# K turned by VectorE and DMA instead of TensorE, and its products with V moved, in a fused attention and feed-forward layer

## What was changed

K is turned without TensorE. VectorE transposes its 32x32 blocks (four instructions for each tile, placed in the U groups), SyncE stores the tile to a DRAM scratch, and four loads bring it back with the blocks in their places on the partitions. The transposes on TensorE and the copies on ScalarE go. The narrow products of a pass are issued ahead of the last of the seven products of up 0 (first tile) and of gate 1 (second tile), with a different order of K's columns, and VectorE adds them after up 0 and within gate 1. In the second pass SyncE's load of q stands later.

```diff
--- before.py
+++ after.py
@@ -58,6 +58,7 @@
             return nc.dram_tensor(name, shape, F32).ap()
 
         q_dram = scratch("q_dram", (NT, P, NK, TILE))
+        turn_dram = scratch("turn_dram", (2 * NT, P // DH, P, TILE))
         u_dram = scratch("u_dram", (NT, P, NK, TILE))
         y_dram = scratch("y_dram", (NT, P, NK, TILE))
         g_dram = scratch("g_dram", (2, P, NK, TILE))
@@ -175,8 +176,9 @@
         k_shut = sem("k_shut")
         k_exp = sem("k_exp")
         k_done = sem("k_done")
-        knat_ready = sem("knat_ready")
-        knat_done = sem("knat_done")
+        k_turned = sem("k_turned")
+        k_turn_stored = sem("k_turn_stored")
+        k_turn_loaded = [sem(f"k_turn_loaded{t}") for t in range(NT)]
         kv_ready = sem("kv_ready")
         kv_added = sem("kv_added")
         u_done = sem("u_done")
@@ -363,9 +365,6 @@
         def up(p, c):
             return gate(p, c) + 1
 
-        def nat_bank(t, b):
-            return 4 + (b + t % 2) % 4
-
         def kv_bank(t):
             return 4 + t % 2
 
@@ -508,6 +507,22 @@
                     sp.dma_start(u_dram[2 * p + j][:, 2 * g_:2 * g_ + 2, :], (hb, g)[g_][:, j::2, :])\
                       .then_inc(u_stored[g_], 16)
 
+            def turn_store(n, region, stored):
+                sp.dma_start(turn_dram[n].rearrange("g p x -> p g x"), region).then_inc(stored, 16)
+
+            def turn_load(n, region, loaded):
+                for g_ in range(P // DH):
+                    own = slice(g_ * DH, (g_ + 1) * DH)
+                    sp.dma_start(region[own, :, :], turn_dram[n][g_].rearrange("(g p) x -> p g x", p=DH)).then_inc(loaded, 16)
+
+            def turn_store_k(t):
+                sp.wait_ge(k_turned, NK * (t + 1))
+                turn_store(t, knat_home(t), k_turn_stored)
+
+            def turn_load_k(t):
+                sp.wait_ge(k_turn_stored, 16 * (t + 1))
+                turn_load(t, knat_home(t), k_turn_loaded[t])
+
             def store_rows(i):
 
                 sp.wait_ge(ln_shift, NB * i)
@@ -555,10 +570,14 @@
                 next_weights(gate(p, 0))
                 store_q(p)
                 store_u(p, 0)
+                turn_store_k(2 * p)
                 next_weights(up(p, 0))
+                turn_load_k(2 * p)
                 store_u(p, 1)
+                turn_store_k(2 * p + 1)
                 if p == 0:
                     next_weights(gate(0, 1))
+                    turn_load_k(1)
                 for c in range(NCP):
                     if p == 0 and c >= 1:
                         if c in (3, 5):
@@ -586,6 +605,8 @@
                         load_wd(0)
                     elif c < NCP - 1:
                         next_weights(gate(1, c + 1))
+                        if c == 0:
+                            turn_load_k(NT - 1)
                     if p == 1 and c >= 1:
                         load_wd_second(c - 1)
                         load_wd(c)
@@ -598,13 +619,6 @@
                         load_x_spread(3)
                         for j in range(2):
                             sp.dma_start(half_of(ra, j), xT[:, :, (2 + j) * TILE:(3 + j) * TILE]).then_inc(xt_ready[j], 16)
-                    if p == 1 and c == 0:
-
-                        sp.wait_ge(kv_added, 1 + NT)
-                        for j in range(2):
-                            sp.wait_ge(q_stored[j], 32)
-                            sp.wait_ge(u_stored[j], 64)
-                        sp.dma_start(half_of(ra, 0), q_dram[0]).then_inc(q_loaded, 16)
                     s = c // 2
                     if p == 1 and c % 2 == 0 and 2 <= c <= 6:
 
@@ -614,6 +628,7 @@
                         sp.wait_ge(w_split, splits(v_ring(1), 5))
                         sp.dma_start(raw[:, :, :], w_o).then_inc(wo_loaded, 16)
                     if p == 1 and c == 1:
+                        sp.wait_ge(kv_added, 1 + NT)
                         sp.dma_start(half_of(ra, 1), u_dram[0]).then_inc(u_loaded, 16)
                     if p == 1 and c % 2 == 1 and c >= 3:
 
@@ -625,6 +640,13 @@
                                      y_dram[0][:, 2:4, :].rearrange("p a n -> p (a n)")).then_inc(y_loaded[0], 16)
                     if p == 1 and c < NCP - 1:
                         load_ops(up(p, c + 1))
+                    if p == 1 and c == 0:
+
+                        sp.wait_ge(kv_added, NT)
+                        for j in range(2):
+                            sp.wait_ge(q_stored[j], 32)
+                            sp.wait_ge(u_stored[j], 64)
+                        sp.dma_start(half_of(ra, 0), q_dram[0]).then_inc(q_loaded, 16)
                     if p == 1 and c % 2 == 0 and 2 <= c <= 6:
 
                         sp.wait_ge(y_done, NK * s)
@@ -1031,16 +1053,6 @@
                 in_place(BLOCK_21, c21_done)
                 in_place(BLOCK_12, c12_done)
 
-            def k_nats(t):
-                if t == 0:
-                    act.wait_ge(x_split, 2 * NB)
-                    act.wait_ge(t_split, 4)
-                if t == 2:
-                    act.wait_ge(g_stored, 32)
-                for b in range(NB):
-                    act.wait_ge(knat_ready, NB * t + b + 1)
-                    act.activation(knat_home(t)[:, b, :], bank[nat_bank(t, b)][:, :], ACT.Copy).then_inc(knat_done, 1)
-
             def gate_silus(gamma):
                 def in_place(i, done):
                     act.wait_ge(done, gamma + 1)
@@ -1116,7 +1128,6 @@
                 u_silus(p, 0)
                 if p == 0:
                     v_silus(0, range(0, NB))
-                k_nats(2 * p)
                 snapshot(group(p, U0 + 1))
                 if p == 0:
                     v_silus(1, range(0, 2))
@@ -1124,7 +1135,6 @@
                 u_silus(p, 1)
                 if p == 0:
                     v_silus(1, range(2, NB))
-                k_nats(2 * p + 1)
                 snapshot(gate(p, 0))
                 weight_his(up(p, 0))
                 down_his(NCP * p)
@@ -1376,8 +1386,19 @@
                 gamma = group(p, U0 + j)
                 home = (hb, g)[j]
                 c22(gamma, home[:, BLOCK_22, :])
+                k_turn(2 * p + j, range(0, 1))
                 c21(gamma, home[:, BLOCK_21, :])
+                k_turn(2 * p + j, range(1, 2))
                 c12(gamma, home[:, BLOCK_12, :])
+                k_turn(2 * p + j, range(2, NK))
+
+            def k_turn(t, which):
+                dve.wait_ge(k_done, 8 * (t // 2 + 1))
+                if t >= 2:
+                    dve.wait_ge(g_stored, 32)
+                for m in which:
+                    dve.transpose(knat_home(t)[:, :, m * P:(m + 1) * P].rearrange("p g (b n) -> p g b n", b=NB),
+                                  half_of(rb, t % 2)[:, m, :].rearrange("p (b g n) -> p g b n", b=NB, n=DH)).then_inc(k_turned, 1)
 
             def gate_blocks(gamma, meanwhile=None):
                 if gamma % NG == GATE0:
@@ -1565,12 +1586,11 @@
                 u_blocks(p, 0)
                 u_sums(group(p, U0 + 1))
                 u_blocks(p, 1)
-                kv_add(2 * p)
                 u_sums(gate(p, 0))
                 gate_blocks(gate(p, 0))
-                kv_add(2 * p + 1)
                 u_sums(up(p, 0))
                 up_blocks(NCP * p, up(p, 0))
+                kv_add(2 * p)
                 for c in range(1, NCP):
                     C = NCP * p + c
                     u_sums(gate(p, c))
@@ -1580,7 +1600,7 @@
                         z_blocks(c // 2 - 1, range(0, 2))
                         gate_blocks(gate(p, c), lambda: z_blocks(c // 2 - 1, range(2, NB)))
                     else:
-                        gate_blocks(gate(p, c))
+                        gate_blocks(gate(p, c), (lambda: kv_add(2 * p + 1)) if c == 1 else None)
                     if by_seven(C - 1):
                         f_add_seven(C - 1, 0)
                         u_sums(up(p, c))
@@ -1724,7 +1744,7 @@
                                    first and k == 0, k == 1, not first)
                 done.then_inc(prod_done, 1)
 
-            def run_group(gamma, meanwhile=None):
+            def run_group(gamma, meanwhile=None, at_sixth=None):
                 pe.wait_ge(c11_done, gamma)
                 if gamma == 0:
                     pe.wait_ge(t_sum_dve, 2)
@@ -1742,33 +1762,23 @@
                 one_product(gamma, 4, BA, A12, 4, False)
                 pe.wait_ge(u3_done, gamma + 1)
                 one_product(gamma, 5, BD, A22, 5, False)
+                if at_sixth:
+                    at_sixth()
                 pe.wait_ge(c22_done, gamma + 1)
                 one_product(gamma, 6, BC, S4, 6, False)
 
-            def transpose_k(t):
-                pe.wait_ge(k_done, 8 * (t // 2 + 1))
+            def accumulate_kv(t):
+                pe.wait_ge(k_turn_loaded[t], 16 * (P // DH))
+                pe.wait_ge(v_done, NB * (t + 1))
                 if t == 0:
                     pe.wait_ge(v_biased, 2 * NB)
                 elif t == 2:
```

(23 more changed lines are left out.)

## What the kernel has to compute

```python
xn = layernorm(x)                          # x: (1, 2048, 512)
q = k = xn @ Wqk + bqk                     # q and k are the same product
v = silu(xn @ Wv + bv)
u = silu(xn @ Wu + bu)
q, k = elu(heads(q)), elu(heads(k))        # (1, 16, 2048, 32)
kv  = einsum('bhnd,bhne->bhde', k, heads(v))   # 32 x 32 for each head, summed over tokens
out = einsum('bhnd,bhde->bhne', q, kv)
s = (u * layernorm(out, ln_g, ln_b)) @ Wo + bo
g = silu((silu(xn @ w_gate.T) * (xn @ w_up.T)) @ w_down.T)
x = x + s * g
```

## Baseline

| | |
|---|---|
| time, median of 3 runs | 691.43 us (690.96 to 694.25) |
| the profiled execution, time | 692.08 us |
| its span in the trace | 690.3 us |
| TensorE (PE) busy | 680.4 us, 99% |
| VectorE (DVE) busy | 489.8 us, 71% |
| ScalarE (ACT) busy | 277.6 us, 40% |
| GpSimd (POOL) busy | 333.5 us, 48% |
| granted TensorE clock | full, in all of 40 slices |
| moved by DMA | 163.25 MB, 236 GB/s mean |

### Its profile

One profiled execution on the slowest core, in us unless ns is written; L12 is line 12 of the kernel. 1 busy time (PEld: TensorE's weight loads), 2 busy tenths in 40 slices (PEclk: granted clock), 3 DMA queues, 4 the chain that ended last, 5 costly groups with the idle time before them and its releaser, 6 DMA issues.

```text
span 690.3 us, 10369 instructions
## 1 busy us (share of the span) xinstructions
PE 680.4 (99%) x3624; PEld 563.6 (82%) x3624; DVE 489.8 (71%) x751; ACT 277.6 (40%) x477; POOL 333.5 (48%) x310
## 2 busy tenths in 40 slices
PE   8999999999999999999999999999999999999997
PEld 7778788888887788888888878888888888888886
DVE  6795365667579568778554366878797788969884
ACT  4578744345243434345455422225042313341340
POOL 4568679696778959782000004224050404134542
PEclk9999999999999999999999999999999999999999
DMA  6159987997848667460688865649595965724683
GB/s 233 57 208 349 355 290 259 310 397 268 306 134 295 233 227 270 176 221 33 214 305 290 295 231 161 232 149 359 155 318 174 373 213 177 259 78 147 250 315 143
DMA packets 99027, 163.25 MB, mean 236 GB/s; under 512 B 9888, under 2 KB 47008, under 8 KB 96160
## 3 DMA queue, kind: packets, MB, share of 16 engines
q1 hardware_dynamic: 98976, 162.58, 67.7%
HBM read 94.12 MB, written 68.43 MB: 235 GB/s over the span
## 4 chain that ended last, share of the span: by engine, by line
PE 89%; DVE 8%; issue 2%; DMA 1%; ACT 1%; SPq 0%; POOL 0%; DVEq 0%; ACTq 0%; POOLq 0%
PE bank L1637 28%; PE bank L1639 28%; PE bank L1638 28%; PE bank L1841 2%; PE bank L1850 1%; PE bank L1771 1%; PE bank L1760 1%; DMA raw<-in_w_v 1%; DVE stats L1176 1%; DVE f L1508 1%; DVE hb L1351 1%; DVE hb L1410 1%; DVE xt_lo L1276 1%; DVE ra L1228 0%; DVE xt_lo L1531 0%
## 5 line engine op out<-in xcount | busy, mean ns | idle before, releaser
L1637 PE MATMUL bank<-xt_hi,wop_hi 128*128 128x512 f32 x352 | 138.0, 392 | 1.3 <-DVE u L1334 1.1
L1639 PE MATMUL bank<-xt_hi,wop_lo 128*128 128x512 f32 x352 | 137.0, 389 | 0.0
L1638 PE MATMUL bank<-xt_lo,wop_hi 128*128 128x512 f32 x352 | 137.0, 389 | 0.0
L1637 PE MATMUL bank<-xb_hi,wop_hi 128*128 128x512 f32 x272 | 106.6, 392 | 0.0
L1639 PE MATMUL bank<-xb_hi,wop_lo 128*128 128x512 f32 x272 | 105.9, 389 | 0.0
L1638 PE MATMUL bank<-xb_lo,wop_hi 128*128 128x512 f32 x272 | 105.9, 389 | 0.0
L741 POOL TENSOR_TENSOR hb<-hb 128x512 f32<-128x512 f32 x7 | 11.3, 1615 | 179.5 <-DVE hb L1433 179.5
L1063 ACT ACTIVATE h_hi<-hb 128x512 fp32r<-128x512 f32 x57 | 34.3, 631 | 126.1 <-DVE hb L1410 125.2
L1637 PEld LDWEIGHTS bank<-xt_hi,wop_hi 128*128 128x128 f32 x352 | 66.1, 188 | 16.3 <-DVE u L1334 2.3
L1637 PE MATMUL bank<-h_hi,wd 128*128 128x512 f32 x200 | 78.2, 391 | 0.1
L1638 PE MATMUL bank<-h_lo,wd 128*128 128x512 f32 x200 | 77.8, 389 | 0.0
(11 more groups left out here) (158 smaller groups left out, 1265.6 us busy)
## 6 DMA issues: line engine op xcount, KB each, us to landing
ops_dram<-wop_hi SPq DMA_DIRECT2D x60, 256.0 KB, 4.5
ops_dram<-wop_lo SPq DMA_DIRECT2D x60, 256.0 KB, 4.5
wop_hi<-ops_dram SPq DMA_DIRECT2D x60, 256.0 KB, 3.4
wop_lo<-ops_dram SPq DMA_DIRECT2D x60, 256.0 KB, 4.4
raw<-in_w_in SPq DMA_DIRECT2D x20, 512.0 KB, 4.1
wd<-seven_dram SPq DMA_DIRECT2D x7, 896.0 KB, 6.1
raw_down<-in_w_down SPq DMA_DIRECT2D x8, 512.0 KB, 5.5
q_dram<-rb SPq DMA_DIRECT2D x4, 1024.0 KB, 6.6
```

The costliest lines, as they stand in the source:

```text
L1637: pe.matmul(out, w[0], a[0], start=first, stop=False, skip_group_check=onto)
L1638: pe.matmul(out, w[0], a[1], start=False, stop=False, skip_group_check=onto)
L1639: return pe.matmul(out, w[1], a[0], start=False, stop=last, skip_group_check=onto)
```

## Expected

The prediction took TensorE to bound the kernel, busy 680.4 of 690.3 us. From 691.4 us it took a gain of 8 and added stalls of 11, giving 694.4 us, with a range of 686.5 to 699.5.

## Measured

New time over old: 1.0343, so slower.

The changed kernel takes 716.4 us (median of 4 runs, 713.35 to 718.01) against 691.94 us of the kernel before, a ratio of 1.0343 (95% interval 1.0300 to 1.0387). It is slower by 3.4%, where 0.4% had been forecast.

A forecast was written before the change was run, and what follows sets the result against it.

The forecast's parts named there:

- a gain of 8: TensorE's stream: 64 transposes removed give back about 7 us, perhaps fewer waits and issue pauses; 7 to 9 us, say 8.
- stalls of 11: Waits for the store of u from g: second pass stalls by about 6 us, first by about 5.
- the first wait: Gate 0, both passes: VectorE may not write g before the store of u from g has landed.
- let 1 MB pass before it: SyncE's queue: four loads of turned K issue ahead of the store of u, 1 MB moves first; landing at 394 to 397.
- cushion: Second pass, 383.26 to 387.19 us: narrow products and transposes keep TensorE busy; the change removes these 3.9 us, in first pass too.
- a full granted clock: Whole kernel before: TensorE busy 680.4 of 690.3 us at full granted clock, with next to no waits.
- the small steps: VectorE's 16 transposes, 0.7 us each, fall into idle time in u groups; turned K lands well before its new place.
- The way to the other side: DMA queue has room, stores land as early as before, only lost cushion counts: some 3 us stall, about 686.5 us; faster by over 0.5%: 0.23.

## Review

### Why the prediction was wrong

The forecast was 694.4 us, a gain of 8 against stalls of 11, in a range of 686.5 to 699.5; measured were 716.4. The direction and the first wait (VectorE's gate work for the store of u from the tile g) were named rightly, four steps were not.

**The main cause, which the prediction counted at a fraction: the store and the loads of the turned K go through DMA engines that were already near full there.** With the same issues and waits but a sixteenth of the bytes the kernel was 1.2% slower than the kernel before (701.9 us), with all of them 3.4% (716.4); with these transfers left out altogether 0.8% (699.4). So some 15 us of the loss of some 24 are their volume (bytes or rows, which was not told apart), and some 3 us, hardly clear of the noise, their issues and waits in SyncE's order. The prediction looked only at the store of u from g, let 1 MB pass before it and still had it land about as fast as before. The stretches themselves, read with their DMA share, would have told more. First the kernel before, then the changed one (windows: PE, PEld, DVE, ACT and POOL busy, then granted clock, DMA share, GB/s):

```profile
60.00:100.00 40.00, 39.30 (x434) 32.70 (x433) 17.10 (x31) 27.37 (x50) 31.66 (x34) 1.00 0.94 336
370.00:400.00 30.00, 28.74 (x385) 23.94 (x384) 9.90 (x18) 11.87 (x21) 0.00 (x0) 1.00 0.90 313
370.00:415.00 45.00, 43.74 (x451) 36.36 (x450) 20.86 (x37) 16.14 (x28) 2.20 (x2) 1.00 0.81 276
```

```profile
60.00:100.00 40.00, 30.77 (x126) 24.64 (x124) 14.56 (x23) 21.88 (x40) 25.58 (x28) 0.87 1.01 356
370.00:415.00 45.00, 33.90 (x150) 27.77 (x148) 20.52 (x31) 15.30 (x25) 0.00 (x0) 0.92 0.96 336
```

At a share of 0.94 and 336 GB/s there is little room for the 4.2 MB that are added in each pass. At 350 GB/s they are 12 us of transfers, an estimate from these rates. Over 370 to 415 us the kernel before has a share of 0.81, so the second pass has some room, but most of it behind the stretch in which the store of u lies. What stands behind or beside the added transfers comes later: the store of u, the store of weights that ScalarE waits for, the weights themselves. The mean over the whole span, 236 GB/s, hid this. The Trainium skill, page "DMA: Bandwidth & Descriptors", section "Specifications", puts the HBM limit of one core at about 358 GB/s. The 356 GB/s of the changed kernel's first stretch lie there, but the traces also go above: the kernel before to 389 GB/s at 60 to 75 us, and the changed kernel with g freed of its store to 369 GB/s over the whole 60 to 100 us. So the figure is near what a full stretch moves here and is no hard stop.

**The stalls were expected as 6 us in the second pass and 5 in the first; they were 12.8 and 8.1.** That the gate's work must wait for the store of u from g, and that TensorE's products between u 1 and gate 0 had been a cushion for it, held: with no transfers of the turned K the kernel still stalled by 5.6 us in the second pass and was 0.8% slower than before. In the second pass the landing was mis-sized. It had taken 7.5 us from the issue, and now it took 12.2, which is 4.7 of the 6.8 us that the stall had over its forecast. With a sixteenth of the bytes the same store, issued likewise just as TensorE ran out of work, landed in 4.9 us and the stall was 5.5. The moment of issue was about right there. Four issues of 0.4 to 1.2 us were to bring the store to 387.7 to 390.9 us, for a product due near 389.6; it came at 403.76, with TensorE out of work at 403.90. In the first pass the issue was later than four loads explain: 82.50 us in place of 76.47, of which the loads took 3.6, and the rest is the turned K's store and slower issues of weights (nine in 10.4 us in place of 8.9). But this wait is not the sum of the loss either: with g made free of the store and all transfers kept, the kernel still took 710.1 us, as TensorE then waited 7.9 us for ScalarE, held up by a late store of weights, and 3.8 us for late weights.

**The clock was left out of the sum.** The prediction opened with a full granted clock and let it stand. Once TensorE idled for 8.1 and 12.8 us, the next 10 and 12 products ran at a granted clock of 0.50, 1.2 GHz, and started 0.43 us apart in place of 0.23; 13 more did so behind a pause of 2.9 us, in all about 7 us. The Trainium skill, page "TensorE: Matmul & The Clock Gate", section "What's actually happening", says that the clock is gated by how busy the array has been of late, and the two clock levels of this trace, with the lower one behind idle stretches, agree. Not every stall costs it: in the kernel with g freed a wait of 2.9 us at 87.5 us was followed by products 0.23 us apart.

**The gain of 8 us was not there.** The transposes did cost 1.75 us a set, 7 us, and TensorE is spared them. But with neither the transfers nor the wait for g the kernel took 692.4 us, 0.3% less than before: TensorE was busy for 5.3 us less and idle for 5.2 us more. In the first pass the cushion had covered the weights too: TensorE waits 3.6 us for ScalarE, ScalarE 5.1 us for the store of weights to land. Pauses in the issue of the narrow products grew as well, from 1.8 us to 2.7 in that run and 4.5 in the changed kernel, where the prediction had hoped they would go.

Right were the small steps: VectorE's transposes took 0.70 us each and fitted into its gaps, and TensorE never waited for the turned K. The way to the other side that was named, stores that land as early as before, 3 us of stall and 686.5 us, did not come. Even with no transfers of the turned K the stalls were 6.5 us, in part because the store of the second pass landed 10.4 us after its issue in place of 7.5, so the price of the lost cushion with an unchanged landing was not measured. Its time was out of reach all the same: with neither the transfers nor the wait for g the kernel gained 0.3% and not 0.7%.

What stays open: which of bytes and rows fills the engines, why the store landed later even with no transfers of the turned K, and what sets the pauses in issue.

### What to carry to other kernels

Before moving work from a full engine to DMA, read DMA share and GB/s of the very stretch where the transfers will lie, not the mean of the run: here the mean was 236 GB/s, but the share in these stretches was 0.94 and 0.90, and 4.2 MB more in each pass cost some 15 us. Then list every wait that ends on a DMA in that stretch, with its slack, since taking work from the bounding engine uses up the slack of all of them at once: here freeing the first wait, 20.9 us long, gave back 8 us of 24, as the next ones took its place. Count lost clock with long stalls: here about 2 us behind each of the two.

### What was not expected of the hardware

- SyncE's issues took longer where the DMA engines were full. In the changed kernel loads of weights took 0.32 to 0.43 us to issue from 382 to 387 us, at a DMA share of 0.68, and six in a row took 1.2 to 1.4 us each from 391.96 us on, at 1.02. That the one causes the other was not tested.
- A pause of 2.87 us inside the narrow products of one tile (128 instructions in the trace), with nothing waited for in the trace, was followed by half the clock as well: the 13 products behind it stepped by 0.43 us. In five of the six kernels with the new placement such pauses, 1.3 to 2.9 us, sit at the same two places, ahead of the last 2 of these instructions in the first pass and ahead of the last 22 in the second, at the second tile of each; with the store of u issued ahead of the loads only the first is there, and one of 1.5 us lies between wide products.
- Transfers and lost cushion together cost more than the sum of each: 1.6% with like transfers added to the kernel before, 0.8% with the transposes gone and no transfers, 3.4% with both.
